# GpSimd's list copy and clearings among the three gathers of a group

## The diff under test

The copy of the next group's list (`index`) moves from behind the third gather to between the second and the third. The clearing that stood there moves behind the third gather; it clears rows 1 or 2 of `idle` in turn, by the group's number. The copy's wait for a free buffer moves with it.

```diff
@@ -1979,9 +1979,10 @@
                     e.indirect_dma_start(gbuf[:, draw(n), r, 0:width], None, table,
                                          bass.IndirectOffsetOnAxis(ap=c.pick[:, draw(n), r:r + 1], axis=0)
                                          ).then_inc(c.drawing[draw(n)].sem, 16)
-                    if r < BUNCH - 1:
-                        e.memset(c.idle[:, r, :], 0.0)
-                index(i, n + 1)
+                    if r == 1:
+                        index(i, n + 1)
+                    else:
+                        e.memset(c.idle[:, 1 + (LEAD + n) % 2 if r else 0, :], 0.0)
             index(0, -LEAD)
             for n in range(-LEAD, 0):
                 fetch(0, n)
```

## The computation

```python
# L0 (two convolutions), L1 and L2 (five layers) each contain
agg = jax.ops.segment_sum(h[src] * norm[:, None], dst, num_segments=n)       # L0
aggregated = jax.ops.segment_sum(x[src], dst, num_segments=num_nodes)        # L1
m = jax.nn.relu(h[src] + edge_attr)                                          # L2
agg = jax.ops.segment_sum(m, dst, num_segments=n)
# L3: two transformer convolutions with a softmax over the edges of a node
```

## The kernel as it stood

| | |
|---|---|
| time before, median of 3 runs | 11052.38 us (11037.01 to 11057.64) |
| the profiled execution: its own time, its span | 11045.45 us, 11043.6 us |
| busy: TensorE / VectorE / ScalarE / GpSimd | 67% / 50% / 41% / 63% |
| gathers of `_mixed`, from `rows_key` and `rows_hidden` | 2,682 and 894 (1,192 groups of three) |
| their busy time, and GpSimd's idle time before them | 2649.0 + 882.3 us, and 999.9 + 334.9 us |
| clearings between them | 2,384, 546.5 us busy |
| mean granted TensorE clock, as a share of full speed | 0.814 |

### Its profile

How to read it: one execution, slowest core, us unless ns; L and a number is a source line. 1 busy time by engine, 2 the same in 40 slices (tenths; PEclk the granted TensorE clock), 3 DMA queues, 4 the chain that set the end, 5 groups by cost and what they waited for, 6 DMA issues and landing times. The chain is left out here.

```text
span 11043.6 us, 261628 instructions
## 1 busy us (share of the span) xinstructions
PE 7422.2 (67%) x61807; PEld 6103.8 (55%) x61808; DVE 5554.8 (50%) x14938; ACT 4574.2 (41%) x11428; POOL 7010.6 (63%) x11106
## 2 busy tenths in 40 slices
PE   5547757768858878877887886886455555455555
PEld 3435545547747757766766775774344453344454
DVE  6645543444445555555555555555344557245547
ACT  0023333333334454444444445444444554355454
POOL 2667677767767747647646655663766763767663
PEclk6568879979979989988998998997666677677777
DMA  1245533333335545545545555562444453455453
GB/s 46 79 128 155 154 95 92 93 119 111 114 118 177 180 129 177 174 128 181 178 132 177 178 157 153 180 174 92 130 134 140 144 149 99 119 149 145 142 148 101
DMA packets 1224483, 1511.26 MB, mean 137 GB/s; under 512 B 206846, under 2 KB 806434, under 8 KB 1207895
## 3 DMA queue, kind: packets, MB, share of 16 engines
q1 hardware_dynamic: 1016374, 1055.75, 30.6%
q0 software_dynamic: 207712, 450.99, 15.8%
HBM read 1276.37 MB, written 229.67 MB: 136 GB/s over the span
## 5 line engine op out<-in xcount | busy, mean ns | idle before, releaser
L1979 POOL DMA_INDIRECT rings<-rows_key,pick x2682 | 2649.0, 988 | 999.9 <-issue 751.9
L2106 PE MATMUL wide<-bigDEF,bigC 128*128 128x128 bf16 (+2 forms) x32256 | 2092.7, 219 | 736.4 <-issue 534.5
L2001 ACT ACTIVATE rings<-iota,pairs 128x128 f32<-128x128 f32 x3576 | 1172.1, 390 | 3124.2 <-remote 1690.3
L2106 PEld LDWEIGHTS wide<-bigDEF,bigC 128*128 128x128 bf16 x32256 | 1807.1, 102 | 1050.3 <-issue 1005.7
L2217 DVE TENSOR_TENSOR bigDEF<-bigDEF,part 128x128 f32 (+1 forms) x3576 | 1015.8, 284 | 2108.6 <-remote 863.0
L1233 POOL DMA_INDIRECT bigDEF<-rows_key_value,idx x1664 | 1633.6, 982 | 346.7 <-issue 260.6
L2071 PE MATMUL part<-rings 128*128 128x128 f32 (+1 forms) x7152 | 1162.3, 300 | 540.0 <-issue 186.8
L2071 PEld LDWEIGHTS part<-rings 128*128 128x128 f32 (+1 forms) x7152 | 951.0, 191 | 715.3 <-issue 676.9
L1344 PE MATMUL part<-bigB,rings 128*128 x3328 | 725.9, 385 | 746.3 <-issue 343.8
L1344 PEld LDWEIGHTS part<-bigB,rings 128*128 128x128 f32 x3328 | 635.9, 281 | 834.2 <-issue 832.3
L1979 POOL DMA_INDIRECT rings<-rows_hidden,pick x894 | 882.3, 987 | 334.9 <-issue 277.0
(11 more groups left out here) (426 smaller groups left out, 11503.0 us busy)
## 6 DMA issues: line engine op xcount, KB each, us to landing
bigC<-sheaf_hots SPq DMA_DIRECT2D x1152, 256.0 KB
rings<-in_attr SPq DMA_DIRECT2D x2235, 64.0 KB
bigC<-sheaf_attr SPq DMA_DIRECT2D x120, 1024.0 KB
walk_value<-bigDEF SPq DMA_DIRECT2D x416, 256.0 KB
rings<-walk_value SPq DMA_DIRECT2D x416, 256.0 KB
rings<-sheaf_steps SPq DMA_DIRECT2D x192, 256.0 KB
sheaf_hots<-bigC SPq DMA_DIRECT2D x192, 256.0 KB
bigB<-sheaf_hots SPq DMA_DIRECT2D x192, 256.0 KB
```

The lines of the kernel that those rows point to most:

```text
L1979: e.indirect_dma_start(gbuf[:, draw(n), r, 0:width], None, table, bass.IndirectOffsetOnAxis(ap=c.pick[:, draw(n), r:r + 1], axis=0)).then_ ...
L2001: e.activation(to[:, r, :], c.iota[:, :], ACT.Abs, bias=c.relL[:, bass.ds(q * BUNCH + r, 1)], scale=-1.0).then_inc(c.near.sem, 1)
L2106: last = e.matmul(to, hot, terms, start=x < LOT and x % batch == 0 and j == 2, stop=x >= MARCH - LOT, skip_group_check=True)
```

## Expected

Most GpSimd time was taken as off the path to the end, with consumers setting the pace where buffers ran short. Of 245 us of TensorE waits, 75 should go, so 10,977 us; predicted 10,975, between 10,890 and 11,040.

## On the chip

New time over old: 1.0412, so slower.

The changed kernel takes 11,516.76 us (median of 9 runs, 11,462.71 to 11,531.90) against 11,052.42 us of the kernel before in the same rounds: ratio 1.0412, 95% interval 1.0388 to 1.0435. It is 4% slower, where 0.7% faster was forecast.

What follows compares the result with a forecast made beforehand.

Steps and rivals of the forecast that it cites:

- GpSimd's saving: Eight gather passes: a group of three gathers costs GpSimd 4.01 us instead of 4.64, about 750 us over 1,192 groups.
- a copy that waits for a buffer would only wait longer: In 292 groups the copy waited 289 us for TensorE's buffers; there a faster GpSimd gains nothing.
- The gain that was counted: TensorE's waits for late gathers, 99.6 us direct and 145.6 via ScalarE's relu: 75 of these 245 us should go.
- The first gather of each pass: Start of each of eight passes: half of the 245 us of waits, which the change does not make earlier.
- The step that failed: Groups where the copy waits for a buffer: consumers set the pace, so a faster GpSimd only waits longer; no cost counted.
- The rival that was named: Buffer wait before the third gather delays TensorE 0.5 us in a third of 292 groups: about 11,100 us; slower overall 0.07.

## Review

### Why the prediction was wrong

**The main cause.** The change took away a pause that TensorE lived on. While GpSimd issues gathers by index in close succession, TensorE's own instructions come in slow steps: one or two matmuls every 0.74 us, where 24 take 1.5 us otherwise. Before the change every group of three gathers ended with a break of 0.98 us (a copy of 0.19 and 0.79 of waiting for it); after it the break is 0.39 us. TensorE's idle time before the matmuls with the table's one-hot matrices that the profile calls issue (it shows nothing that was waited for) rose from 594 to 1,059 us, and the kernel became 4.1% slower.

**Shown, from four sides.** With the changed order kept and only the pause put back, the kernel took 0.9946 of the time before (0.9927 to 0.9965). With the old order kept and only the pause taken away, it took 1.0414 (1.0367 to 1.0460), just as the change does. With the gathers replaced by DMAs of GpSimd without an index, of the same bytes and packets, the issue idle fell to 73 us and the time to 9,752 us (a single execution) against 11,329 for the kernel before on that chip. And in the changed kernel's own trace the slow steps fall where gathers follow each other closely: of the time of the first three gathers behind a break of over 0.9 us, TensorE spends 1.5%, 1.0% and 4.6% in this idle time, of the fourth to the sixth 39%, 60% and 56%.

**GpSimd's saving was right.** The prediction put a group at 4.01 us instead of 4.64; measured, where GpSimd waits for no buffer, were 3.99 us. It said that a copy that waits for a buffer would only wait longer; it did, 1,223 us in place of 289.

**The gain that was counted came in part.** The prediction took 245 us of TensorE's waits for late gathers (99.6 direct, 145.6 by way of the relu) and expected 75 of them to go. 222 were left (61.5 and 160.2), so 24 went. VectorE's waits for gathers fell from 164.9 to 57.2 us. The first gather of each pass stayed as late as it was, as assumed. This term was too large by some 50 us, a small part of the miss of 542 us.

**The step that failed** is that GpSimd acts on TensorE only through the buffers that it fills: where the consumers set the pace, "a faster GpSimd only waits longer", and its faster pace costs TensorE nothing. That term was put at nothing without a reason. The two engines have another tie, and what it cost is on the page: the matmuls with the one-hot matrices, which read nothing that GpSimd gathers, grew by 313 us of idle and 211 us of busy time, 524 us in all. The busy part has two sources, whose shares were not separated. A matmul that starts alone counts its whole 219 ns, where in a row the next one starts 56 ns later. And the mean granted clock fell from 0.814 to 0.788 of full speed; behind one slow stretch it was 0.50 (1.2 GHz, the lower of its two levels), and 14 of these matmuls took 1.88 us there, where 24 take 1.50 at full clock.

**The sign that stood in the profile before.** The largest idle time of these matmuls was already issue, 594 us in 1,166 pieces. The prediction does not mention it and did not ask which engine was at work in those pieces. The trace before could have told: TensorE's share of this idle time grew within each group, 2.7%, 7.4% and 14% of the time of the first, second and third gather.

**The rival that was named** (the earlier wait for a buffer makes the third gather late, about 11,100 us) is not what happened: with that wait in its new place and the pause back, nothing is lost.

**What was ruled out.** Not the amount of DMA traffic: packets and bytes are the same in the fast kernel without gathers by index. Not the order, as above. Not the mean rate of the gathers: from the first to the last gather of each pass the changed kernel took 6,446 us in all and the kernel before 5,948, for the same 1,192 groups, so its mean rate is the lower one. Not a need of GpSimd to stand still: with sixteen short clearings in the break of 1.10 us, 0.77 us of it busy, the kernel took 1.0002 of the time before (0.9990 to 1.0015), and breaks of 0.60 and 0.85 us gave 1.0212 and 1.0110. Not more loading of instructions either: of the two DMA queues for instructions one has 155 packets and 2.54 MB in both profiles, about 16.4 KB each, the other 242 packets before and 241 after, 1.97 MB, about 8.1 KB each. The Trainium skill ("Runtime: NRT & Kernel Launch", section "Instruction fetch mechanics") has each sequencer refill its memory in blocks of 16 KiB by a DMA queue of its own; the packets of the first queue agree with the block size, those of the second are half of it. And not slow reading of operands: where matmuls with the one-hot matrices follow each other at full clock, 24 of them take 1.50 us before and after. The Trainium skill ("SBUF — State Buffer", section "SBUF: two separate sides") says that DMA and the engines' reads of SBUF don't hold each other up; the 1.50 us agree with it, and what grew here is the time between matmuls.

**What stays open.** By which path the gather holds up TensorE's instructions is not shown, nor whether the index or the spread of its rows over the table does it: the DMAs without an index also loaded rows that lie together. How long a break must be is known only for one in every group: at 0.85 us a loss of 1.1% was left, at 1.10 us none. Nor is it shown why the new order with the pause is 0.5% faster than the kernel before.

### What to carry to other kernels

Idle time of a busy engine that the profile puts down to issue is not a constant of that engine: look at what the other engines do in those microseconds, GpSimd's gathers by index above all. Before removing a wait of GpSimd between gathers, ask whether the engine that bounds the stage, TensorE here, does its work in that wait; a break of about 1 us behind every three gathers was worth 4% here. The larger prize is fewer or no gathers by index beside a dense stream of matmuls. Without the index the same DMAs took 0.861 of the time; that kernel leaves out the selection of rows, and GpSimd's work on each DMA was shorter too, so the figure bounds the prize.

### What the runs showed of the hardware that was not expected

- Gathers by index that GpSimd issues in close succession slow TensorE's instructions, though they share no buffer and no wait: it then starts one or two matmuls per step of about 0.74 us. In the changed kernel the first three behind a break of over 0.9 us hardly do it (at most 4.6% of their time), the fourth to the sixth do (39% to 60%). For other engines it is not shown: VectorE's semaphore instructions took 74 ns on average at those times in the changed kernel against 22 ns at others, but that is a few long ones; the median was 21 ns at both, and in the kernel before the mean was 21 ns.
- A DMA of GpSimd without an index takes it 0.55 us in place of 0.96 to 0.99, and shows no such effect: 73 us of issue idle in place of 1,059.
- Short clearings of GpSimd overlap: six of 32 columns, 146 ns each, took 0.43 us together, and sixteen of 12 took 0.77 us. That is why two of the breaks came out shorter than meant.
